# Weight sums of a blocked-product transformer layer placed at other tiles, with a second load buffer

### What does this kernel compute?

```python
x = x + attention(layernorm(x), Wq, Wk, Wv)      # x (8, 4096, 1024), causal softmax
def ffn(x):                                       # 8 experts, two of them for each token
    logits = einsum('bsd,ed->bse', x / norm(x), centroids / norm(centroids)) + einsum('bsd,ed->bse', x, w_route)
    gates = top_2_softmax(logits)
    h = gelu(einsum('bsd,edh->bseh', x, w1) + b1)     # w1 (8, 1024, 512)
    return einsum('bse,bsed->bsd', gates, einsum('bseh,ehd->bsed', h, w2) + b2)
x = x + ffn(layernorm(x))
```

### What was edited?

The w1 sums stand at tiles 9, 10, 13, 14 and 17 to 19, with two raw buffers that are loaded tiles ahead and three buffers for the sums. The sixteen casts, four of which stood among the V tiles and twelve behind them, are spread: three behind the V tiles, two at tile 0, three each at tiles 1 to 3, two at tile 4. The x sums begin at V tile 17 instead of 12. The query sums of group 1 go ahead of the residual of tile 3; two pieces of group 3 are asked for at tile 11; the first loads of the w1 ring move from the start of group 5 to tile 22.

```diff
--- before.py
+++ after.py
@@ -32,8 +32,14 @@
 CW_AFTER = 6
 FIRST = 3
 QK_BEHIND = (5, 8)
-X_SUMS_FROM = 12
-CASTS_BEHIND = (14, 18, 22, 26)
+X_SUMS_FROM = 17
+CASTS_AT = {0: (3, 4), 1: (5, 6, 7), 2: (8, 9, 10), 3: (11, 12, 13), 4: (14, 15)}
+W1_SUMS_AT = {9: (0,), 10: (1,), 13: (2,), 14: (3,), 17: (4, 5), 18: (6,), 19: (7,)}
+RAW_LOADS_AT = {8: (0,), 9: (1,), 10: (2,), 12: (3,), 13: (4,), 14: (5,), 17: (6, 7)}
+RAW_BUF = (0, 0, 0, 1, 0, 1, 0, 1)
+RAW_WAIT = (1, 2, 4, 4, 6, 6, 8, 8)
+SUM_BUF = (0, 0, 1, 1, 2, 0, 2, 2)
+SUMS_STORED = (0, 1, 2, 3, 4, 4, 6, 7)
 W2_SUMS_AT = {20: 5, 21: 4, 22: 7, 23: 6, 24: 3, 28: 2}
 W2_LOADS_AT = {5: 7, 9: 6, 13: 5, 17: 4, 18: 3, 21: 2, 25: 1, 29: 0}
 
@@ -214,7 +220,8 @@
         aR = aV + 2 * NT * VW - SLOTS * 4096
         wring = [at("wring%d" % i, [128, KD, 256], BF16, aR + 4096 * i)[0] for i in range(SLOTS)]
         wur = [at("wu%d" % i, [128, 4, 256], BF16, aR + 2048 * i)[0] for i in range(8)]
-        w1r, _ = at("w1r", [128, 2, KD, 256], BF16, aR)
+        w1r = [at("w1r0", [128, 2, KD, 256], BF16, aR)[0],
+               at("w1r1", [128, 2, KD, 256], BF16, aR - 8192)[0]]
         w2t = [at("w2t%d" % e, [128, 3, 2, 512], BF16, aR - 6144 * (8 - e))[0]
                for e in range(NEXP)]
         wk, _ = at("wk_s", [128, KD, D], BF16, aV + 24 * VW * 2)
@@ -237,7 +244,8 @@
                   + [at("xp%d_%d" % (gi, 4 + i), [128, 4, 256], BF16,
                         aP + 28672 + 2048 * i)[0] for i in range(2)] for gi in BLOCKED]
         w1ds = [at("w1d0", [128, 4, 4, 256], BF16, aP + 24576)[0],
-                at("w1d1", [128, 4, 4, 256], BF16, aR - 8192)[0]]
+                at("w1d1", [128, 4, 4, 256], BF16, aP + 20480)[0],
+                at("w1d2", [128, 4, 4, 256], BF16, aP + 16384)[0]]
         qsum, _ = at("qsum", [128, 4, 4, 256], BF16, aR + 8192)
         qb, aQ = at("qb", [128, KD, 512], BF16)
         gbc, _ = at("gbc", [128, NEXP, 512], BF16, aQ)
@@ -1115,16 +1123,20 @@
                 v.tensor_tensor(b12, b22, b12, ALU.subtract).then_inc(e_lts, 1)
 
             def w1_sums(e):
-                w1d = w1ds[min(e // 2, 1)]
-                a11, a12 = w1r[:, 0, 0:4, :], w1r[:, 0, 4:8, :]
-                a21, a22 = w1r[:, 1, 0:4, :], w1r[:, 1, 4:8, :]
-                v.wait_ge(d_raw, 16 * (e + 1))
+                w1d, raw = w1ds[SUM_BUF[e]], w1r[RAW_BUF[e]]
+                a11, a12 = raw[:, 0, 0:4, :], raw[:, 0, 4:8, :]
+                a21, a22 = raw[:, 1, 0:4, :], raw[:, 1, 4:8, :]
+                v.wait_ge(d_raw, 16 * RAW_WAIT[e])
                 if e == 0:
                     v.wait_ge(a_p, 7 * UNIT_BASE[3])
                 else:
-                    v.wait_ge(d_ws, 16 * e)
+                    v.wait_ge(d_ws, 16 * SUMS_STORED[e])
                 if e == 2:
                     v.wait_ge(e_c, 12)
+                if e == 4:
+                    v.wait_ge(e_c, 16)
+                if e == 5:
+                    v.wait_ge(a_p, 7 * UNIT_BASE[5])
                 chain(v.tensor_tensor(w1d[:, 0], a21, a22, ALU.add))
                 chain(v.tensor_tensor(w1d[:, 1], w1d[:, 0], a11, ALU.subtract))
                 v.tensor_tensor(w1d[:, 2], a11, a21, ALU.subtract)
@@ -1224,6 +1236,9 @@
                     score_add12(gi, k)
                 for tl in range(4):
                     n = 4 * gi + tl
+                    if n == 3:
+                        v.wait_ge(e_c, 4)
+                        query_sums(1)
                     residual(n)
                     if n >= 1 and n <= 28:
                         ln2_shift(n - 1)
@@ -1235,10 +1250,8 @@
                         gates_turned(0)
                     if tl == 2 and 2 <= gi + 1 <= 4:
                         query_sums(gi + 1)
-                    if n == 3:
-                        query_sums(1)
-                    if 9 <= n <= 16:
-                        w1_sums(n - 9)
+                    for e in W1_SUMS_AT.get(n, ()):
+                        w1_sums(e)
                     if n in W2_SUMS_AT:
                         weight_sums(W2_SUMS_AT[n])
                     if gi == NG - 1 and tl > 0:
@@ -1496,10 +1509,6 @@
             for gi in range(NG):
                 if gi == 5:
                     s.wait_ge(a_p, 7 * UNIT_BASE[5])
-                    s.wait_ge(d_wc, 16 * 16)
-                    s.wait_ge(d_ws, 16 * NEXP)
-                    for ws in range(SLOTS):
-                        load_w1(ws)
                 if gi in BLOCKED:
                     unit_exps(gi)
                 else:
@@ -1510,12 +1519,17 @@
                         if n >= 1:
                             ln2_rstd(n - 1)
                         if n == 22:
+                            s.wait_ge(d_wc, 16 * 16)
+                            s.wait_ge(e_ws, NEXP)
+                            for ws in range(SLOTS):
+                                load_w1(ws)
                             gate_exp(0)
                         for m in ((0, 1, 2), (3, 4, 5), (6, 7), ())[tl]:
                             query_out(gi + 1, m)
             ln2_rstd(27)
             load_table(nc, [AF.Gelu])
             s.wait_ge(d_cst, 32)
+            s.wait_ge(d_ws, 16 * NEXP)
             for p in range(32):
                 gelu(p)
                 if p % 2 == 1 and p // 2 + SLOTS < 16:
@@ -1620,8 +1634,6 @@
             gp.memset(gtm[:], 0.0).then_inc(e_z, 1)
             for t in range(NT):
                 ln1_apply(t)
-                if t in CASTS_BEHIND:
-                    cast_w1(CASTS_BEHIND.index(t))
                 if t == QK_BEHIND[0]:
                     gp.dma_start(out=wq[:], in_=wq_h.rearrange("(oc p) d -> p oc d", p=128)
                                  ).then_inc(d_wq, 16)
@@ -1630,7 +1642,7 @@
                                  ).then_inc(d_wk, 16)
             gp.wait_ge(e_a, 16)
             gp.memset(vK[:, :, 1024:1025], 1.0).then_inc(e_one, 1)
-            for i in range(len(CASTS_BEHIND), 16):
+            for i in range(3):
                 cast_w1(i)
             for gi in range(NG):
                 if gi == 5:
@@ -1640,6 +1652,8 @@
                     n = 4 * gi + tl
                     if n >= 1 and n <= 28:
                         ln2_apply(n - 1)
+                    for i in CASTS_AT.get(n, ()):
+                        cast_w1(i)
                     if n in W2_LOADS_AT:
                         load_w2(W2_LOADS_AT[n])
             for n in range(28, NT):
@@ -1732,6 +1746,7 @@
             def load_group(gx):
                 if gx == 0:
                     sp.wait_ge(a_p, 7 * UNIT_BASE[5])
+                    sp.wait_ge(d_ws, 16 * 6)
                 elif gx == 1:
                     sp.wait_ge(e_rmm, q_job(7, 7) + 1)
                 else:
@@ -1742,14 +1757,16 @@
                 sp.wait_ge(d_wc, 16 * 16)
                 if e == 0:
                     sp.wait_ge(e_c, 8)
-                else:
-                    sp.wait_ge(e_ws, e)
-                sp.dma_start(out=w1r[:], in_=w1_scr[2 * e:2 * e + 2].rearrange(
+                elif e == 3:
+                    sp.wait_ge(e_c, 12)
+                else:
+                    sp.wait_ge(e_ws, 1 + max(j for j in range(e) if RAW_BUF[j] == RAW_BUF[e]))
+                sp.dma_start(out=w1r[RAW_BUF[e]][:], in_=w1_scr[2 * e:2 * e + 2].rearrange(
                     "h p (kd c) -> p h kd c", kd=KD)).then_inc(d_raw, 16)
 
             def store_sums(e):
                 sp.wait_ge(e_ws, e + 1)
-                sp.dma_start(out=ws_scr[e], in_=w1ds[min(e // 2, 1)][:]).then_inc(d_ws, 16)
+                sp.dma_start(out=ws_scr[e], in_=w1ds[SUM_BUF[e]][:]).then_inc(d_ws, 16)
 
             def load_unit(gx, i):
                 s, k = STREAM[i]
@@ -1802,18 +1819,20 @@
                 store_x_sum(p)
             for n in range(NT):
                 if n % 4 == 0 and n // 4 in BLOCKED:
-                    load_pieces(n // 4, PREFETCHED[n // 4], 4 * units(n // 4))
+                    load_pieces(n // 4, {3: 6}.get(n // 4, PREFETCHED[n // 4]), 4 * units(n // 4))
                 if n + 3 < NT:
                     reload_x(n + 3)
                 if 1 <= n <= 28:
                     store_ln2(n - 1)
                 store_x2(n)
-                if 9 <= n <= 16:
-                    store_sums(n - 9)
-                if 8 <= n <= 15:
-                    load_raw(n - 8)
+                for e in W1_SUMS_AT.get(n, ()):
+                    store_sums(e)
+                for e in RAW_LOADS_AT.get(n, ()):
+                    load_raw(e)
                 if n % 4 == 0 and n // 4 + 1 in BLOCKED:
                     load_pieces(n // 4 + 1, 0, PREFETCHED[n // 4 + 1])
+                if n == 11:
+                    load_pieces(3, 4, 6)
                 if n == 18:
                     load_group(0)
                 if n == 26:
```

### What does the profiler show before the change?

One profiled execution on the slowest core, in us unless ns is written; L12 is line 12 of the kernel. 1 busy time (PEld: TensorE's weight loads), 2 busy tenths in 40 slices (PEclk: granted clock), 3 DMA queues, 4 the chain that ended last, 5 costly groups with the idle time before them and its releaser, 6 DMA issues.

```text
span 1595.5 us, 30436 instructions; the slowest of 8 cores (1576.2 to 1595.5 us)
## 1 busy us (share of the span) xinstructions
PE 1534.0 (96%) x10260; PEld 959.9 (60%) x10260; DVE 760.6 (48%) x1821; ACT 492.5 (31%) x1058; POOL 174.3 (11%) x237
## 2 busy tenths in 40 slices
PE   7999999999999796999999999999999999999998
PEld 4444445676676554655544765847758577585773
DVE  4663402142334243437575463754637546375462
ACT  1333331042231312222341441623516235162340
POOL 3321200000000010111111101011010110101101
PEclk9999999999999898999999999999999999999999
DMA  7982893252538668485878867868678686886841
GB/s 176 217 214 73 161 122 113 67 163 76 134 92 246 196 157 292 119 206 151 216 234 199 236 163 225 250 160 252 167 217 263 166 241 177 224 251 171 253 127 67
DMA packets 200295, 288.52 MB, mean 181 GB/s; under 512 B 47896, under 2 KB 116032, under 8 KB 197840
## 3 DMA queue, kind: packets, MB, share of 16 engines
q1 hardware_dynamic: 151248, 199.48, 42.8%
q0 software_dynamic: 18368, 56.67, 17.1%
q10 hardware_dynamic: 30528, 30.42, 7.3%
HBM read 243.50 MB, written 66.13 MB: 194 GB/s over the span
## 4 chain that ended last, share of the span: by engine, by line
PE 80%; DMA 12%; DVE 4%; issue 1%; SPq 1%; POOL 1%; ACT 0%; DVEq 0%; POOLq 0%; ACTq 0%
PE psB L741 12%; PE psA L741 11%; PE psC L704 8%; PE ptr L704 5%; DMA w1r<-w_scr 4%; PE psA L618 4%; PE psA L619 4%; PE psB L620 4%; PE psB L704 3%; PE psA L704 3%; PE prt L704 3%; PE psC L478 3%; PE psC L492 3%; DMA xb<-x 3%; PE psC L553 2%; PE psC L460 2%
## 5 line engine op out<-in xcount | busy, mean ns | idle before, releaser
L618 PE MATMUL psA<-vK,pT 128*128 128x344 bf16 x528 | 163.3, 309 | 0.2 <-DVE pT L979 0.2
L619 PE MATMUL psA<-vK,pT 128*128 128x344 bf16 x528 | 163.0, 309 | 0.0
L620 PE MATMUL psB<-vK,pT 128*128 128x337 bf16 x528 | 162.0, 307 | 0.0
L741 PE MATMUL psB<-w2r,hT 128*128 128x512 bf16 x512 | 117.8, 379 | 0.0
L741 PE MATMUL psA<-w2r,hT 128*128 128x512 bf16 x512 | 117.3, 379 | 0.0
L1569 POOL TENSOR_SCALAR ln<-xb,small 128x1024 bf16<-128x1024 f32 x32 | 43.6, 1364 | 598.7 <-DVE small L1003 598.0
L1065 DVE TENSOR_TENSOR hT<-hT,gbc 128x512 bf16<-128x512 bf16 x224 | 85.9, 420 | 40.5 <-ACT hT L1461 40.5
L985 DVE RECIPROCAL small<-psB 128x1 f32<-128x1 f32 x32 | 5.3, 167 | 207.0 <-PE psB L620 207.0
L1608 POOL DMA_DIRECT2D xo<-x_scr x64 | 34.5, 539 | 587.9 <-DMA out<-xo 254.7
L1187 DVE TENSOR_TENSOR xo<-psA,xo 128x512 f32<-128x512 f32 x64 | 44.2, 690 | 106.7 <-PE psA L741 85.7
L1187 DVE TENSOR_TENSOR xo<-psB,xo 128x512 f32<-128x512 f32 x64 | 44.1, 690 | 100.6 <-PE psB L741 85.9
(11 more groups left out here) (263 smaller groups left out, 2890.2 us busy)
## 6 DMA issues: line engine op xcount, KB each, us to landing
wu<-ws_scr SPq DMA_DIRECT2D x133, 256.0 KB, 6.6
xb<-x SPq DMA_DIRECT2D x64, 512.0 KB, 5.7
wu<-w_scr SPq DMA_DIRECT2D x84, 256.0 KB, 6.8
xp<-xc_scr SPq DMA_DIRECT2D x72, 256.0 KB, 5.0
x_scr<-xb SPq DMA_DIRECT2D x32, 512.0 KB, 7.1
xo<-x_scr POOLq DMA_DIRECT2D x64, 256.0 KB, 5.6
out<-xo POOLq DMA_DIRECT2D x64, 256.0 KB, 5.8
hT<-ws_scr SPq DMA_DIRECT2D x49, 256.0 KB, 6.4
```

The source lines that it names most:

```text
L618: pe.matmul(psA[:, 0:344], lhs, vK[:, j, P0:P1], start=st, stop=sp)
L619: pe.matmul(psA[:, 512:856], lhs, vK[:, j, P1:P2], start=st, stop=sp)
L620: mm = pe.matmul(psB[:, 0:337], lhs, vK[:, j, P2:1025], start=st, stop=sp)
L741: mm = pe.matmul(dst, lhs, rhs, start=(i == 0 and (st == 0 or opens)), stop=(i == 15 and st > 0), skip_group_check=(st in (2, 4, 5, 6)))
```

### What were the times without the change?

| | |
|---|---|
| time | 1595.66 us median of 3 (1593.0 to 1595.7) |
| profiled execution | 1597.07 us, its span on the slowest core 1595.5 us (cores 1576.2 to 1595.5) |
| TensorE busy | 1534.0 us, 96% |
| VectorE, ScalarE, GpSimd busy | 760.6, 492.5, 174.3 us |
| HBM | 288.52 MB moved by the DMA queues, mean 181 GB/s |

### Did it help?

New time over old: 1.0067, so slower.

The changed kernel takes 1606.68 us (median of 20 runs, 1597.48 to 1875.28) against 1595.26 us before; the ratio is 1.0067, 95% interval 1.0043 to 1.0091: slower by 0.7%.

The account below looks back on a forecast made before the run. TensorE, busy 96% of the span, bounds the kernel where the change acts; 26.9 us of waits and some 7 of clock give 34 us, less 3 for casts and 3 for late sums: 28 us off, 1567 us, range 1556 to 1583.

Parts of the forecast that it names:

- the forecast had allowed 6: New waits added: 3 us around group 1 from casts beside tiles 1 to 4, 3 us at the masks of group 5.
- the waits at the starts of groups 3 and 4: TensorE's waits at line 553, all on the path: 11.9 us for u2s, 9.8 for pieces, 2.5 for a residual.
- u2s and residual (11.9 + 2.5 us): Starts of groups 3 and 4: waits for VectorE's copy of a score product (11.9 us) and a residual (2.5 us), removed.
- the pieces: Starts of groups 3 and 4: 9.8 us wait for loads standing on SyncE behind the w1 sums' stores, removed.
- the clock: Two 40 us stretches within 470 to 650 us: granted clock at 0.83 and 0.87 of full speed; some 7 us gained.
- The 2.7 us for the query sums of group 1: Group 1: TensorE's 2.7 us wait for query sums, on the path, removed by putting them ahead of a residual.
- 3 us for the casts: Just before and into group 1: eleven casts beside tiles 1 to 4 add 3 us of new waits.
- The way to the other side: Group 1: casts slow pieces, six units wait 6 us each, taking back 36 us; 1604 us; chance of slower 0.04.
- 3 us for the late sums: Group 5: last sums wait for loads issued only at tile 17 and may hold back the masks, 3 us.
- the 28 us: Whole kernel: the net gain forecast, 34 us won less 3 us for casts and 3 us for last sums.

### Why was the prediction wrong?

- **Main cause.** The change put transfers just ahead of loads that TensorE needs, and the two new waits ate what the removed waits gave. Median over the cores, the scores of group 1 went from 44.3 to 61.0 us (+16.7) and group 5 from 18.1 to 29.3 us between scores and context (+11.2): 27.9 us lost, where the forecast had allowed 6, and where groups 3 and 4 won 9.8 + 12.6 = 22.4 us. With the casts alone moved, in the kernel before, group 1 took 61.3 us and the ratio was 1.0055. With those casts left out of the changed kernel, group 1 took 48.5 us; with the last two w1 sums moved behind the masks, group 5 took 18.1 us again.
- **What the prediction had right.** It took the waits at the starts of groups 3 and 4 as being on the path, and they were: u2s and residual (11.9 + 2.5 us) went to zero and the pieces from 9.8 to 5.1 us on the slowest core, and the clock came back there from 0.83 and 0.87 to 1.00 and 0.96. The size was less: these waits and the clock were put at some 31 us, and the two groups became 22.4 us shorter. The 2.7 us for the query sums of group 1 brought nothing: with the casts back in their old places the group took 47.0 us, not less than 44.3.
- **The step that failed: 3 us for the casts.** The prediction saw casts running into group 1 and gave them 3 us, beside the reading that casts took 51.9 us to land in a crowd where a piece took 5.0. The two had never met: in the kernel before, all casts had landed by 241 us, and the first piece was asked for at 269.7 us. Stores of a piece's size that SyncE had issued among the casts of that same kernel took 59.9 us (median of three). In the changed kernel one piece, asked for 1.7 us after three casts were issued (323.6 and 321.9 us), took 20.8 us to land on the slowest core, and TensorE stood 19.1 us, as the products behind it wait in order. The clock then fell too: 0.74 in the 40 us around the wait. On another core, pieces of this stretch landed in 20.0 us, and in 6.1 us with the casts left out.
- **The way to the other side.** The prediction named it: pieces of group 1 slowed by the casts, six waits of 6 us, 1604 us. The cause is the one that came, as one wait of 19 us. That 1604 us lies near the measured 1606.7 us is in part luck: the casts cost 16.7 us in group 1 and not 36, and the masks and the smaller gain in groups 3 and 4 made up the rest.
- **The other term that was mis-sized: 3 us for the late sums.** The order was read rightly (loads issued only at tile 17, masks behind the sums), but the landing was not: seven 1 MB transfers stood in 42 us, the raw load took 27.5 us against a median of 10.4 before, and TensorE waited 12.4 us for the masks.
- **What was not in the sum.** The V tiles ended 6.3 us earlier (first query block at 178.8 us against 185.1), in a kernel where neither casts nor the early x sums stand among them. With the casts alone moved they ended 2.9 us earlier; with the casts back but x sums from tile 17, the block came at 189.4 us, later than before, so the two moves are not additive.
- **What the steps do not explain.** On the median core the changes add up to +3.7 us: -6.3 (V tiles), +16.7 (group 1), -9.8 and -12.6 (groups 3 and 4), +11.2 (masks of group 5), +1.7 (router's tokens), +0.7 and +2.1 (experts). So the two waits show why none of the 28 us came, and not why the time, that of the slowest core, rose by some 10 us. On the slowest core of each profiled execution the first expert product came at nearly the same time (775.6 us before, 776.1 after); the difference lies behind it, where the stretch from first output to end took 765.1 us instead of 757.3. TensorE waited 7.1 us there for VectorE to add outputs, instead of 2.6, and VectorE 25.9 us for loads of x, instead of 6.7. All kernels with the sums in their new places show 754 to 756 us for that stretch on the median core, the kernel before and the one with the casts alone moved 752.1. Why the slowest core loses more was not isolated and stays open.
- **Gains were hard to keep.** With the casts back in their old places and the last two sums behind the masks, the kernel took 1594.9 us (ratio 0.9979, 0.995 to 1.0008): each time something else then waited or took longer, the V tiles or the router's tokens. Only with thirteen of the sixteen casts left out and those two sums behind the masks did it take 1585.5 and 1587.5 us (two runs), against 1593.4 for the kernel before on the same chip.

### What carries over to other kernels?

A transfer off the path is priced by what is asked for within its landing time, not by its own length: look for the next small load that the bounding engine will need, and put the landing time seen under a crowd (20.8 us) in place of the quiet one (5 us). Before two landing times of one window are read as a price and its effect, look at the times of issue: transfers of one window need not have met. When sums are moved from one stage to a later one, list what stands behind them on the same engine there; here it was the masks. Waits found at one place can be removed and be met again elsewhere, so add up the time from stage to stage, not only the waits.

### What was not expected of the hardware?

- A load of 256 KB issued on SyncE landed in 20.8 us beside three 512 KB casts issued on GpSimd; in the kernel before, pieces, which met no cast, landed in 5.0 us (median).
- With the last two sums behind the masks, SyncE needed 19.66 us to issue four transposed loads amid the 1 MB transfers (13.31 us of it for the first), where the median issue of such a load on that core took 1.31 us.
- Removing a 2.7 us wait of TensorE for the query sums of group 1 did not shorten the group: with the casts back in their old places, it took 47.0 us against 44.3, now with a 3.9 us wait for a piece on the slowest core. The trace of the changed kernel suggests why: VectorE makes the four sums from 313.5 to 316.3 us, ahead of the residual, and the store that stands on SyncE ahead of that piece waits for the residual, so the piece is asked for later. No run isolates this.
